# Second experts stage: eight buffers for gathered rows and six for rows being added, instead of four and four

### What is the reference?

```python
def ffn(x):                          # NE = 8 experts, top 2, D = 1024
    logits = x @ gate_w.T
    w, sel = top_k(logits, 2); w = softmax(w)
    return sum over k of w[:, k] * (x @ expert_w[sel[:, k]].T)
def attn(x):                         # 16 heads of 64
    q, k = exp(-0.5 * (x @ Wq + bq)**2), exp(-0.5 * (x @ Wk + bk)**2)
    v = x @ Wv + bv
    return (sum(q * k, per head) * v) @ Wo + bo
x = x + 0.5 * ffn(layernorm(x))
x = x + attn(layernorm(x))
x = x + 0.5 * ffn(layernorm(x))
```

### What does the change do?

The buffers for gathered rows and for rows being added get a number for each experts stage. The first stage keeps four of each. The second has eight for gathered rows (the four halves of YB, and the four XH, whose last use for other data is before the stage) and six of the XB for the products. Gather b+7 now stands between scatter b-1 and scatter b, the first eight gathers stand ahead of everything, and an eviction waits for the add six blocks back. No buffer is new in memory.

```diff
@@ -36,8 +36,9 @@
 NXB = 6
 NXA = 8
 NYB = 2
-NXG = 4
+NXG = [4, 8]
 NYS = 4
+NYO = [NYS, 6]
 GA = 2
 GB = 2
 NPAIR = NT // 2
@@ -138,7 +139,7 @@
     Wv = [Wexp[c][:, 6 * D:7 * D] for c in range(NCH)]
     Wo = [Wexp[c][:, 7 * D:8 * D] for c in range(NCH)]
 
-    XG = [YB[i // 2][:, (i % 2) * D:(i % 2 + 1) * D] for i in range(NXG)]
+    XG = [YB[i // 2][:, (i % 2) * D:(i % 2 + 1) * D] for i in range(4)] + [h[:, :] for h in XH]
 
 
     cb_in, cf_in, ids_in, bo_in = sem("cb_in"), sem("cf_in"), sem("ids_in"), sem("bo_in")
@@ -179,13 +180,13 @@
     ids_tr = [sem(f"ids_tr{f}") for f in range(2)]
     idx_done = [sem(f"idx_done{f}") for f in range(2)]
 
-    gathered = [[sem(f"gathered{f}_{i}") for i in range(NXG)] for f in range(2)]
+    gathered = [[sem(f"gathered{f}_{i}") for i in range(NXG[f])] for f in range(2)]
     rows_tr = [sem(f"rows_tr{f}") for f in range(2)]
     rows_t = [sem(f"rows_t{f}") for f in range(2)]
     y_mm = [sem(f"y_mm{f}") for f in range(2)]
     y_lo = [sem(f"y_lo{f}") for f in range(2)]
     y_hi = [sem(f"y_hi{f}") for f in range(2)]
-    scattered = [[sem(f"scattered{f}_{i}") for i in range(NYS)] for f in range(2)]
+    scattered = [[sem(f"scattered{f}_{i}") for i in range(NYO[f])] for f in range(2)]
 
     y_loaded = [sem(f"y_loaded{i}") for i in range(NYB)]
     x1_done = sem("x1_done")
@@ -265,10 +266,10 @@
 
         def experts(f):
             def rows_transposed(b):
-                pe.wait_ge(gathered[f][b % NXG], 16 * (b // NXG + 1))
+                pe.wait_ge(gathered[f][b % NXG[f]], 16 * (b // NXG[f] + 1))
                 if b >= 2:
                     pe.wait_ge(rows_t[f], b - 1)
-                transposes(XG[b % NXG], T16[b % 2]).then_inc(rows_tr[f], 1)
+                transposes(XG[b % NXG[f]], T16[b % 2]).then_inc(rows_tr[f], 1)
 
             rows_transposed(0)
             for b in range(NB[f]):
@@ -547,10 +548,10 @@
 
         def experts(f):
             for b in range(NB[f]):
-                i = b % NYS
+                i = b % NYO[f]
                 ve.wait_ge(y_mm[f], b + 1)
-                if b >= NYS:
-                    ve.wait_ge(scattered[f][i], 16 * (b // NYS))
+                if b >= NYO[f]:
+                    ve.wait_ge(scattered[f][i], 16 * (b // NYO[f]))
                 elif f == 0:
                     ve.wait_ge(xh_stored[0][i], 16 * uses(NT, NYS, i))
                 else:
@@ -695,10 +696,10 @@
             for b in range(NB[f]):
                 if b + 1 < NB[f]:
                     rows_out(b + 1)
-                i = b % NYS
+                i = b % NYO[f]
                 se.wait_ge(y_mm[f], b + 1)
-                if b >= NYS:
-                    se.wait_ge(scattered[f][i], 16 * (b // NYS))
+                if b >= NYO[f]:
+                    se.wait_ge(scattered[f][i], 16 * (b // NYO[f]))
                 elif f == 0:
                     se.wait_ge(xh_stored[0][i], 16 * uses(NT, NYS, i))
                 else:
@@ -852,12 +853,12 @@
                 gp.wait_ge(xh_stored[f][i], 16 * (uses(NT, NYS, i) if f == 0 else uses(NT, 2, i - 2)))
 
             def gather(b):
-                if b >= NXG:
-                    gp.wait_ge(rows_tr[f], b - NXG + 1)
-                gp.indirect_dma_start(XG[b % NXG], None, xh_rows[f][:, :],
+                if b >= NXG[f]:
+                    gp.wait_ge(rows_tr[f], b - NXG[f] + 1)
+                gp.indirect_dma_start(XG[b % NXG[f]], None, xh_rows[f][:, :],
                                       bass.IndirectOffsetOnAxis(ap=IDXG[f][:, b:b + 1], axis=0),
                                       bounds_check=last_token,
-                                      oob_is_err=False).then_inc(gathered[f][b % NXG], 16)
+                                      oob_is_err=False).then_inc(gathered[f][b % NXG[f]], 16)
 
             def scatter(b):
                 gp.wait_ge(y_lo[f], b + 1)
@@ -868,21 +869,21 @@
                         for i in range(NXA):
                             gp.wait_ge(x2_stored[i], 16 * (NT // NXA))
                     if b == NBP:
-                        for i in range(NYS):
-                            gp.wait_ge(scattered[1][i], 16 * uses(NBP, NYS, i))
+                        for i in range(NYO[1]):
+                            gp.wait_ge(scattered[1][i], 16 * uses(NBP, NYO[1], i))
                     gp.indirect_dma_start(x_out[:, :], bass.IndirectOffsetOnAxis(ap=IDXG[f][:, b:b + 1], axis=0),
-                                          XB[b % NYS][:, :], None, bounds_check=last_token, oob_is_err=False,
-                                          compute_op=ALU.add).then_inc(scattered[1][b % NYS], 16)
+                                          XB[b % NYO[1]][:, :], None, bounds_check=last_token, oob_is_err=False,
+                                          compute_op=ALU.add).then_inc(scattered[1][b % NYO[1]], 16)
                     return
                 gp.indirect_dma_start(y_rows[:, :], bass.IndirectOffsetOnAxis(ap=IDXS[:, b:b + 1], axis=0),
                                       XH[b % NYS][:, :], None, bounds_check=last_y_row,
                                       oob_is_err=False).then_inc(scattered[0][b % NYS], 16)
 
-            for b in range(NXG):
+            for b in range(NXG[f]):
                 gather(b)
             for b in range(NB[f]):
-                if b >= 1 and b + NXG - 1 < NB[f]:
-                    gather(b + NXG - 1)
+                if b >= 1 and b + NXG[f] - 1 < NB[f]:
+                    gather(b + NXG[f] - 1)
                 if f == 0 and b < 64:
                     attention_weights(b)
                 scatter(b)
@@ -1037,8 +1038,8 @@
 
         for i in range(NXA):
             sy.wait_ge(x2_stored[i], 16 * (NT // NXA))
-        for i in range(NYS):
-            sy.wait_ge(scattered[1][i], 16 * uses(NB[1], NYS, i))
+        for i in range(NYO[1]):
+            sy.wait_ge(scattered[1][i], 16 * uses(NB[1], NYO[1], i))
 
     ctx.close()
     return nc
```

### What does the profiler show before the change?

The page is one execution under the profiler, slowest core; times in us unless marked ns, Lnnn a source line. Parts: engine busy times, 40 slices in busy tenths (PEclk is TensorE's granted clock), DMA queues, the critical chain, the costliest instruction groups (busy, mean ns, idle before and its releaser), DMA issues.

```text
span 1562.3 us, 31015 instructions; the slowest of 8 cores (1521.2 to 1562.3 us)
## 1 busy us (share of the span) xinstructions
PE 1181.0 (76%) x8672; PEld 748.8 (48%) x8672; DVE 633.0 (41%) x1756; ACT 698.4 (45%) x1323; POOL 634.3 (41%) x625
## 2 busy tenths in 40 slices
PE   1022220999999947999999999999638888988878
PEld 1022210455555526877777777777313343444433
DVE  3056452111111134788788877785421111111111
ACT  2055540333333325767677667776312333333332
POOL 4044542566666631122322223222234555454554
PEclk9999999999999978999999999999769999999999
DMA  9999948566666543333334333321668678587783
GB/s 198 186 232 238 227 139 272 138 158 167 160 159 157 134 111 126 109 110 110 124 109 130 111 102 111 115 89 56 155 171 147 118 145 133 103 143 140 135 158 50
DMA packets 90683, 221.74 MB, mean 142 GB/s; under 512 B 19031, under 2 KB 30679, under 8 KB 89504
## 3 DMA queue, kind: packets, MB, share of 16 engines
q0 software_dynamic: 51792, 110.65, 37.2%
q1 hardware_dynamic: 38736, 109.11, 22.3%
HBM read 154.60 MB, written 109.58 MB: 169 GB/s over the span
## 4 chain that ended last, share of the span: by engine, by line
PE 58%; DMA 13%; issue 9%; SPq 5%; DVE 4%; another core or an unknown queue 3%; ACT 3%; POOL 3%; DVEq 1%; ACTq 1%; POOLq 0%
PE P L288 25%; DMA YB<-xh_rows,RWX 8%; PE P L387 8%; PE P L344 6%; PE P L350 6%; PE P L368 6%; PE P L216 5%; SPq L949 3%; POOL x_out L873 2%; DMA xh_rows<-XH 2%; DVE XB L561 1%; DMA YB<-y_rows 1%; ACT XT L764 1%; DMA IDT<-lists,TBI 1%
## 5 line engine op out<-in xcount | busy, mean ns | idle before, releaser
L288 PE MATMUL P<-Wexp,XT 128*128 x2384 | 563.0, 388 | 28.1 <-issue 13.9
L288 PEld LDWEIGHTS P<-Wexp,XT 128*128 128x128 bf16 x2384 | 234.0, 99 | 299.8 <-issue 74.8
L216 PE MATMUL P<-CB,XH 128*128 128x128 bf16 x768 | 73.0, 252 | 208.0 <-ACT XH L680 159.3
L839 POOL DMA_INDIRECT lists<-IDS,RWX x128 | 127.5, 996 | 223.0 <-issue 78.5
L561 DVE TENSOR_SCALAR XB<-P,WROW 128x512 f32<-128x512 f32 x78 | 58.6, 751 | 344.5 <-PE P L288 337.9
L873 POOL DMA_INDIRECT x_out<-XB,RWX x78 | 123.9, 1588 | 178.8 <-DVE XB L561 141.3
L692 ACT COPY XT<-P 128x1024 bf16<-128x1024 bf16 x149 | 150.6, 1011 | 96.5 <-PE P L216 95.8
L857 POOL DMA_INDIRECT YB<-xh_rows,RWX x149 | 154.5, 1037 | 57.1 <-issue 50.1
L216 PEld LDWEIGHTS P<-CB,XH 128*128 128x128 bf16 x768 | 58.9, 113 | 218.8 <-issue 211.6
L711 ACT ACTIVATE XB<-P,WROW 128x512 f32<-128x512 f32 x78 | 53.6, 687 | 236.9 <-PE P L288 232.3
L918 POOL TENSOR_TENSOR XB<-XB,Wexp 128x512 f32<-128x512 f32 x48 | 59.9, 1268 | 236.4 <-ACT XH L680 236.4
(11 more groups left out here) (108 smaller groups left out, 1451.2 us busy)
## 6 DMA issues: line engine op xcount, KB each, us to landing
XB<-x_in SPq DMA_DIRECT2D x56, 512.0 KB
Wexp<-w_exp POOLq DMA_DIRECT2D x64, 256.0 KB, 39.9
xh_rows<-XH SPq DMA_DIRECT2D x64, 256.0 KB
YB<-y_rows SPq DMA_DIRECT2D x32, 512.0 KB, 4.4
x_out<-XB SPq DMA_DIRECT2D x24, 512.0 KB, 2.7
w_exp_bf<-Wexp SPq DMA_DIRECT2D x8, 1024.0 KB, 22.2
Wqk<-w_attn POOLq DMA_DIRECT2D x32, 128.0 KB
w_vo_bf<-w_attn POOLq DMA_DIRECT2D x32, 128.0 KB
```

Source lines behind the costliest of these rows:

```text
L216: ins = pe.transpose(dst16[:, c * 128:(c + 1) * 128], src[:, c * 128:(c + 1) * 128], ID)
L288: ins = pe.matmul(bank[2 + 2 * (b % 2) + h][:, :], XT[b % 2][:, c * 128:(c + 1) * 128], Wexp[c][:, bass.ds(at_h[h], 512)], start=(c == 0), ...
L839: gp.indirect_dma_start(lists[f][:, :], bass.IndirectOffsetOnAxis(ap=RWI[:, col], axis=0), IDS[:, (2 * t + k) * EW:(2 * t + k + 1) * EW], ...
```

### What were the times without the change?

| what | value |
|---|---|
| time, median of 3 runs | 1560.01 us (1559.31 to 1579.29) |
| profiled execution, its own time | 1563.99 us |
| span of its slowest core (core 5) | 1562.3 us |
| spans of cores 0 to 3 | 1521.2 to 1523.7 us |
| spans of cores 4 to 7 | 1547.7 to 1562.3 us |
| granted TensorE clock, mean of each core | 0.959 to 0.967 |
| PE busy on core 5 | 1181.0 us (76%) |
| DMA busy share by POOL's dynamic queue (q0) over the span | 37.2% |

### Faster or slower?

Change in run time: -5.4%.

With eight buffers for gathered rows and six for rows being added, the kernel takes 1505.6 us in the median of ten executions (1475.99 to 1589.71), against 1567.22 us before (1559.31 to 1580.22, ten executions). In six of the ten executions of the kernel after, some cores ran longer than in the rest; the ratio is taken from the other four, which came at 1476 to 1493 us: 0.9458, 95% interval 0.9394 to 0.9522. On 1560 us that is 0.0542 * 1560 = 85 us, or 1475 us for the kernel after (by the interval, 1465 to 1485 us).

A forecast was written before the change was run, and what follows sets the result against it. The prediction took gather latency to bound the second experts stage, then PE and transfers nearly level at 4.3 to 4.4 us a block: 78 times (5.1 - 4.35) is 58 us, less about 3, so 1560 becomes 1505 us, range 1480 to 1534.

The forecast's parts named there:

- The cause: Second experts stage: bound by gather latency, not PE work; a block every 5.1 us against a PE floor of 3.90 us.
- The mechanism: Second experts stage: gather b+3, queued behind add b-1, has some 8 us; with eight buffers, six blocks, about 24 us.
- The slow products: Second experts stage: weight products behind waits can run 5.39 us instead of about 3.6; gone with the waits.
- The size of the gain: Second experts stage: 78 blocks from 5.1 to 4.35 us give 58 us, less about 3 us drain: 55 us off 1560.
- a bare 3.9 us a block: Second experts stage: case in which blocks run at the PE's own pace of 3.9 us, giving 1466 us for the kernel.
- The number: Whole kernel: forecast time of 1505 us, range 1480 to 1534, from 1560 us.
- The longer drain at the end: End of the second experts stage: a longer drain of adds takes about 3 us off the gain.
- The rival: Second experts stage: adds to x_out on eight cores are themselves the limit, about 1565 us; within 2% 0.12, slower 0.02.

### Why was the prediction right in its cause, and which terms were off?

**The cause, right.** The main cause of the gain is that in the kernel before gathered rows came late, and that they came late because POOL issued gather b+3 only after add b-1. Of the parts of the change, eight buffers for gathered rows alone brought the second experts stage from 390 us to 299 us (ratio to the kernel before 0.934), as the whole change did (299 to 306 us, ratio 0.946); six buffers for adds alone brought it to 385 us. And with four buffers of each, but each gather placed two adds earlier in POOL's program, the stage took 299 us as well. The memory is not what was missing, the lead was: the PE's waits for gathered rows fell from 41.1 to 5.4 us with the whole change, and to 5.3 us with four buffers and the earlier gathers.

**The mechanism, right, and readable in one cycle of the trace before.** The prediction counted two blocks of PE time, some 8 us, against an eviction, an add's issue, the gather's own issue and its landing. One instance, on core 5 of the kernel before (start us, length us, [idle before]):

```profile
1240.34 0.61 PE L216 MATMUL P<-CB,YB 128*128 128x128 bf16 x8
...
1242.36 1.59 POOL L873 DMA_INDIRECT x_out<-XB,RWX  x1 [3.35 <-DVE XB L561]
...
1244.22 1.04 POOL L857 DMA_INDIRECT YB<-xh_rows,RWX  x1 [0.27 <-issue]
...
1245.28 3.62 PE L288 MATMUL P<-Wexp,XT 128*128 x16
...
1249.96 0.61 PE L216 MATMUL P<-CB,YB 128*128 128x128 bf16 x8 [1.06 <-DMA YB<-xh_rows,RWX]
```

A product (of a block b-1) ends at about 1240.4. Its eviction and the issue of its add bring POOL to 1244.22, the gather of block b+3 is issued by 1245.26, and its rows are there at 1249.9, when the PE can go on: 4.6 us after the end of the issue, 5.7 us after its start. The PE had two blocks until then, to about 1248.9, and waited 1.06 us. In the kernel after, a gather has six blocks of 3.90 us, 23 us. The Trainium skill, page "DMA: Bandwidth & Descriptors", section "Anatomy of one DMA — SWDGE (gpsimd) path", fits a transfer at 2.0 us plus its bytes at 436e3 bytes per us, which as an estimate for 256 KB is 2.6 us; this trace shows more, 4.6 to 5.7 us for a gather with an add just ahead of it, and the measurement decides.

**The slow products, right in kind.** The prediction took it that products behind a wait can run long, and would be gone with the waits. The windows view of the kernel before (columns: window, length, busy us of PE, PEld, DVE, ACT, POOL, granted clock, DMA share, GB/s) shows the granted clock of the product that followed the wait above, and of the next one:

```profile
1251.70:1255.20 3.50, 3.50 (x9) 1.23 (x9) 0.00 (x0) 0.03 (x1) 1.56 (x2) 0.54 0.94 170
1257.30:1260.70 3.40, 3.40 (x19) 1.56 (x17) 0.64 (x1) 1.45 (x2) 1.69 (x2) 1.00 0.11 42
```

Behind the wait it was nearly all at the lower level (0.5 of full is 1.2 GHz), then 1.00, which is 2.4 GHz; the first product took 5.39 us, the second 3.62 us. Not every wait has this cost. Of the 22 products that followed a wait for gathered rows on this core, 11 took 4.39 to 5.56 us and 11 took 3.70 to 3.74 us, and the waits ahead of these were up to 2.07 us long:

```profile
1376.04 0.61 PE L216 MATMUL P<-CB,YB 128*128 128x128 bf16 x8 [2.07 <-DMA YB<-xh_rows,RWX]
1377.09 3.70 PE L288 MATMUL P<-Wexp,XT 128*128 x16 [0.45 <-issue]
```
```profile
1377.10:1380.70 3.60, 3.60 (x18) 1.68 (x19) 0.00 (x0) 0.70 (x1) 1.49 (x2) 1.00 1.03 166
```

No product but those behind a wait was slow. Against 3.62 us the 11 slow ones cost 17.4 us together, most of the 19.6 us by which the stage's products got shorter (302.6 to 283.0 us) when the granted clock came to 1.00 over 1190 to 1493 us. So the waits cost about a third more than their own length: the PE's idle time ahead of the transposes (for gathered rows) and ahead of the products fell by 57.0 us, from 41.1 + 24.7 = 65.8 us to 8.8, and 19.6 us of slower products went with it. The Trainium skill, page "TensorE: Matmul & The Clock Gate", section "Part 1: The HAM clock gate (the "warmup" mystery)", has the array's clock gated to 1.2 GHz by recent idleness and back to 2.4 GHz by activity; this trace agrees, with 0.54 behind the first wait and 1.00 at the next product, and it shows that a wait of 2.07 us can also pass at 1.00.

**The size of the gain, too small: the pace after was mis-sized.** The prediction set 4.3 to 4.4 us a block, as PE work (3.90) and transfers (put at about 4.0) were nearly level and would disturb each other. Measured: 3.92 us on core 5, 3.90 us in the mean of the eight cores. Two things were off. The transfers' own pace is about 3.5 us, not 4.0: with half of the products left out, the stage ran at 3.4 to 3.55 us a block on six of the eight cores, the DMA busy 0.97 on core 5 (POOL too issued back to back there in the busiest stretches, a pair in 3.18 us, and the run does not separate its share). The estimate from GB/s reached from 3.4 to 4.2 us, and the prediction took a value from its upper half; it also put a block at 0.68 MB, where the queue's 50.36 MB over 78 blocks are 0.65 MB, which at the 178 GB/s sustained with half of the products is 3.6 us. The one from the busy share, 0.747 of 5.1 us, gave 3.8; over nearly the whole stage (1165 to 1557 us) the share was 0.72, which gives 3.7. And the two flows, at 3.9 and about 3.5 us, added no mutual cost: in the kernel after the PE waited for no gather after the stage's first, at a DMA share of 0.90. That gathers lie ready for several blocks and so absorb the unevenness is the likely reason; no run separates it. The stage gave 89 us where 58 were forecast, and the kernel 85 us of 1560 where 55 were. The prediction itself named the case that held, a bare 3.9 us a block with 1466 us, and put it aside.

**The number, right by luck.** The median of all ten executions, 1505.6 us, meets the forecast of 1505 us, but not for its reasons: the ratio of 0.9458 puts the kernel at 1475 us on the scale of 1560 (interval 1465 to 1485), mostly below the stated 1480 to 1534. The pace of 4.35 us a block that the forecast was added up from was not seen on any core; the stage took 298.6 to 306.4 us, 3.88 to 3.98 us a block.

**The longer drain at the end, wrong.** Three us were taken off for adds that pile up. In the kernel after the last eviction ends at 1494.2 us, its add is issued at 1495.1 us, and the span ends 3.9 us behind the start of that issue, against 3.5 us before: 0.4 us, and no pile of adds at the end.

**The rival, rightly held small.** That earlier gathers would only queue ahead of the adds and make evictions wait is not seen: with eight buffers for gathered rows and the old four for adds, the products waited 0.0 us and no eviction waited for an add. Where the transfers were brought to their limit, with half of the products left out, the evictions did wait for adds, 46.5 us on DVE and 25.0 us on ACT.

### What carries over to other kernels?

When an engine issues loads and stores from one program, count for each load the time from the instruction ahead of it to its use; a load that stands behind a store of fresh results has as its lead only the blocks between them, and more buffers help only as far as they let the load move ahead in the program. Move the load ahead of the store first (here two places, with no more memory), and add buffers if that is not enough. For the pace after, start from the larger of the engine's undisturbed pitch and the transfers' busy time per block; here, at 3.9 and about 3.5 us with rows ready for several blocks, their closeness cost nothing. Where waits go away, count the clock that comes back with them too, but only for the waits behind which the trace before shows slow work, here half of them.

### What did the runs show of the hardware?

With half of the products left out, indirect gathers (up to 256 KB) and indirect adds (up to 512 KB) from one POOL queue on each of eight cores sustained a block in 3.4 to 3.55 us on six of them, 178 GB/s on core 5 at a busy share of 0.97; the prediction had expected a limit near 4.0 us. The queue counts 50.36 MB in the stage, 0.65 MB a block: that is 6 KB for each of a core's 8192 rows, and the other 1792 of the 78 * 128 row places, which only fill up blocks, move next to nothing. The first gather of the stage, with no add ahead of it, was issued from 1178.77 to 1179.78 us in the kernel after and the PE could use its rows at 1182.9 us, 3.1 us after the issue's end; in the kernel before, one with an add just ahead of it took 4.6 us. POOL itself can issue the pair in 3.18 us (1.59 us for the add, 1.05 us for the gather, 0.27 us ahead of each).
